# Differential attention: the second map's factor moves from VectorE to GpSimd, and every odd pair's output strips move from ScalarE to VectorE

## The diff under test

GpSimd makes the factor in two steps: dsum times -lambda, as soon as both exponentials are there, and then times VectorE's inverse. It does so for pair p + 3 right after it has stored rows in its frame p, and ahead of what else the frame holds. VectorE no longer makes the factor. Of the odd pairs, VectorE and not ScalarE copies the output strips from PSUM, at the start of its frame two pairs later.

```diff
+RATIO_AHEAD = 3
 ...
+            scaled = sem("scaled")
 ...
                 def _(pool):
+                    pool.sem_inc(coef_done, NP)
+                    pool.sem_inc(scaled, NP)
 ...
+                    def ratio(it, p):
+                        if absent(it, p):
+                            return
+                        it, p = place(it, p)
+                        pool.wait_ge(long_exped, credited(it, 2 * NP, 2 * p + 1))
+                        pool.wait_ge(short_exped, credited(it, 2 * NP, 2 * p + 1))
+                        to = coef[:, 2 * p:2 * p + 2]
+                        nc.gpsimd.tensor_tensor(to, both(dsum[head_of(p)][:, :, 0], p),
+                                                neg_lam.broadcast_to([P, 2]), ALU.mult).then_inc(scaled, 1)
+                        pool.wait_ge(scaled, credited(it, NP, p))
+                        pool.wait_ge(rec_done, credited(it, NP, p))
+                        nc.gpsimd.tensor_tensor(to, to, rec[:, 2 * p:2 * p + 2], ALU.mult).then_inc(coef_done, 1)
 ...
                             keep_rows(it, p)
+                            ratio(it, p + RATIO_AHEAD)
                             if p == 2:
                                 keep_d1(it, 0)
                             after(it, p)
 ...
+                    for p in range(RATIO_AHEAD):
+                        ratio(0, p)
                     iteration(0, lambda it, p: route(p))
 ...
+                def out_rows_odd(it, p):
+                    if absent(it, p):
+                        return
+                    it, p = place(it, p)
+                    nc.vector.wait_ge(pv_done, credited(it, NP, p))
+                    nc.vector.wait_ge(o_kept, credited(it, NP, p - 2))
+                    nc.vector.tensor_copy(Ob[p % 2][:], ob[:, 0:P + 2 * DH]).then_inc(o_out, 1)
 ...
                     def frame(it, p):            # ScalarE
                         exp_long(it, p + 3, 1)
-                        out_rows(it, p)
+                        if p % 2 == 0:
+                            out_rows(it, p)
                         exp_short(it, p + 3, 1)
 ...
-                def ratio(it, p):
-                    if absent(it, p):
-                        return
-                    it, p = place(it, p)
-                    nc.vector.wait_ge(rec_done, credited(it, NP, p))
-                    nc.vector.scalar_tensor_tensor(out=coef[:, 2 * p:2 * p + 2],
-                                                   in0=both(dsum[head_of(p)][:, :, 0], p), scalar=neg_lam,
-                                                   in1=rec[:, 2 * p:2 * p + 2], op0=ALU.mult, op1=ALU.mult
-                                                   ).then_inc(coef_done, 1)
 ...
-                    dve.sem_inc(coef_done, NP)
 ...
                     def frame(it, p):            # VectorE
+                        if p % 2 == 1:
+                            out_rows_odd(it, p - 2)
                         max_short(it, p + 1, 1)
                         max_long(it, p + 2, 0)
                         inverse(it, p + 1)
                         combine_short(it, p)
-                        ratio(it, p + 1)
                         max_short(it, p + 2, 0)
                         max_long(it, p + 2, 1)
                         combine_long(it, p + 1)
 
                     run_pairs(dve, 2, frame)
+                    out_rows_odd(NIT - 1, NP - 1)
```

## The program it belongs to

```python
attn = softmax(scores + causal)                  # 16 maps, scores = q k^T / sqrt(dh)
attn = attn[:, :nh] - attn[:, nh:] * lmbda       # the second map is taken off the first
out = einsum('bhqk,bhkd->bhqd', attn, v)
o = out * rsqrt(mean(out * out, over groups of 4) + 1e-6)
```

## The kernel as it stood

| | |
|---|---|
| median of 3 runs | 1027.17 us (1026.79 to 1027.37) |
| the profiled execution | 1019.26 us, span 1017.5 us |
| TensorE busy | 907.4 us (89%) |
| VectorE busy | 891.1 us (88%) |
| ScalarE busy | 768.8 us (76%) |
| GpSimd busy | 286.3 us (28%) |
| chain that ended last | PE 33%, DVE 22%, ACT 15%, issue 12% |
| ScalarE's copy to Ob, between 250 and 750 us | 113 times, 341 ns each |

### One profiled run, no edit

One profiled execution on the slowest core, in us unless ns is written; L12 is line 12 of the kernel. 1 busy time (PEld: TensorE's weight loads), 2 busy tenths in 40 slices (PEclk: granted clock), 3 DMA queues, 4 the chain that ended last, 5 costly groups with the idle time before them and its releaser, 6 DMA issues.

```text
span 1017.5 us, 24241 instructions
## 1 busy us (share of the span) xinstructions
PE 907.4 (89%) x6626; PEld 642.1 (63%) x6626; DVE 891.1 (88%) x1748; ACT 768.8 (76%) x2015; POOL 286.3 (28%) x483
## 2 busy tenths in 40 slices
PE   4999985889989899998889888998879999999987
PEld 3877773666666666666666666666646666656676
DVE  5778777999999999999999999999848888878848
ACT  3544445999999999999999999999935555564443
POOL 3000001323332332343200000001146666657510
PEclk9999996999999999999999999999989999999989
DMA  6988977485667758576676647465013333333269
GB/s 210 326 294 293 313 274 195 99 188 144 141 157 168 152 129 191 132 151 147 132 119 110 139 92 146 92 140 108 6 53 106 115 122 110 110 94 114 79 209 308
DMA packets 89649, 157.81 MB, mean 155 GB/s; under 512 B 19612, under 2 KB 48796, under 8 KB 89564
## 3 DMA queue, kind: packets, MB, share of 16 engines
q1 hardware_dynamic: 80544, 137.56, 52.7%
q0 software_dynamic: 9056, 19.67, 6.4%
HBM read 104.70 MB, written 52.49 MB: 154 GB/s over the span
## 4 chain that ended last, share of the span: by engine, by line
PE 33%; DVE 22%; ACT 15%; issue 12%; DMA 1%; ACTq 1%; DVEq 0%; SPq 0%; POOL 0%; POOLq 0%
PE bank L1450 12%; DVE Pr_long L1231 7%; DVE nmax L1181 7%; PE bank L1476 6%; PE bank L1011 5%; ACT Pr_long L1114 5%; ACT Pr_short L1128 5%; DVE nmax L1199 4%; ACT AT L1141 4%; PE bank L1052 2%; PE bank L1517 2%; PE bank L1436 2%; PE bank L1463 1%; PE bank L1013 1%; DVE nmax L1193 1%
## 5 line engine op out<-in xcount | busy, mean ns | idle before, releaser
L1181 DVE TENSOR_REDUCE nmax<-bank 128x1 f32<-128x1024 f32 (+3 forms) x256 | 260.4, 1017 | 5.8 <-PE bank L1013 5.8
L1114 ACT ACTIVATE Pr_long<-bank,nmax 128x1024 f32<-128x1024 f32 (+3 forms) x256 | 252.1, 985 | 9.9 <-DVE nmax L1181 9.7
L1141 ACT COPY AT<-bank 128x512 f32<-128x512 f32 (+3 forms) x384 | 177.2, 493 | 3.8 <-PE bank L1052 1.8
L1011 PE MATMUL bank<-Ks_first,Qs_first 128*128 128x512 f32 (+3 forms) x384 | 123.3, 411 | 28.5 <-ACT Pr_short L1128 18.8
L882 POOL COPY VO<-Ob 128x64 f32 (+1 forms) x128 | 30.2, 236 | 412.8 <-ACT Ob L1150 412.5
L1128 ACT ACTIVATE Pr_short<-bank,nmax 128x128 f32<-128x128 f32 (+3 forms) x256 | 138.4, 541 | 10.0 <-DVE nmax L1199 2.3
L1052 PE MATMUL bank<-ident,Pr_long 128*128 128x128 f32 x832 | 127.5, 280 | 18.4 <-DVE Pr_long L1231 18.3
L1450 PE MATMUL bank<-gu_sb,xsT 128*128 x288 | 137.4, 601 | 3.1 <-ACT xsT L1539 2.1
L1231 DVE SCALAR_TENSOR_TENSOR Pr_long<-Pr_long,coef 128x1024 f32<-128x1024 f32 (+3 forms) x128 | 137.7, 1076 | 0.0
L1011 PE MATMUL bank<-Ks_second,Qs_second 128*128 128x512 f32 (+3 forms) x384 | 119.2, 399 | 20.5 <-ACT Pr_short L1128 20.4
L1013 PE MATMUL bank<-maskb,identb 128*128 128x128 bf16 x512 | 117.7, 233 | 0.0
(11 more groups left out here) (171 smaller groups left out, 1614.0 us busy)
## 6 DMA issues: line engine op xcount, KB each, us to landing
q_parts<-PARTS SPq DMA_DIRECT2D x32, 512.0 KB, 3.5
k_parts<-PARTS SPq DMA_DIRECT2D x32, 512.0 KB, 4.5
Qs_first<-q_parts SPq DMA_DIRECT2D x64, 256.0 KB
Ks_first<-k_parts SPq DMA_DIRECT2D x64, 256.0 KB
Qs_second<-q_parts SPq DMA_DIRECT2D x64, 256.0 KB
Ks_second<-k_parts SPq DMA_DIRECT2D x64, 256.0 KB
X<-x SPq DMA_DIRECT2D x8, 512.0 KB, 5.9
xn_dram<-XN SPq DMA_DIRECT2D x8, 512.0 KB, 6.6
```

The costliest lines, as they stand in the source:

```text
L1011: nc.tensor.matmul(at[:, c0:c1], Qs[head][:, m, q * P:(q + 1) * P], Ks[head][:, m, c0:c1], start=True, stop=(c1 < N))
L1114: nc.scalar.activation(long_probs(p)[:, m, 0:N], long_slot[m][:, 0:N], ACT.Exp, bias=nmax[:, 4 * p + m:4 * p + m + 1], scale=1.0, accum_ou ...
L1141: nc.scalar.copy(AT[u % 6][:, 0:w], tb[u % BANKS][:, 0:w]).then_inc(unit_out, 1)
L1181: nc.vector.tensor_reduce(nmax[:, 4 * p + m:4 * p + m + 1], long_slot[m][:, 0:N], AX.X, ALU.max, negate=True).then_inc(long_maxed, 1)
```

## A guess before measuring

It took VectorE (98.7 of 100 us busy) and ScalarE (98.3) as both full in the attention loop. 1027.2 us + 12 for the late V copy - 5 for VectorE's relief gave 1034 us, range 1022 to 1042.

## Timing with the edit

Run time went up by 1.1%.

| | before | after |
|---|---|---|
| median | 1026.98 us (1026.1 to 1027.37, 4 runs) | 1036.34 us (1034.78 to 1041.02, 4 runs) |
| ratio | | 1.0106, 95% interval 1.008 to 1.0132 |
| profiled execution, span | 1019.26 us, 1017.5 us | 1041.02 us, 1039.3 us |

A forecast was written before the change was run, and what follows sets the result against it.

The forecast's parts named there:

- The late V copy: At a turn's end on GpSimd: factor ahead of sums delays V 1.0 us, next score 0.8 us; 15 turns, +12 us.
- VectorE's relief: In the attention loop: eight factors off VectorE, four PSUM copies on, net -0.4 to 0 us; credited 0.3 a turn, -5 us.
- the second half of the same step: ScalarE loses four 0.34 us copies a turn; in half those places its next exponential waits for VectorE's maximum after the copy.
- Elsewhere the factor has over a microsecond in hand: Away from the turn's end, the factor on GpSimd has over a microsecond before it is used; no cost was added.
- The other side: TensorE, 10% idle, catches up and absorbs the late V copy; freed work counts fully: -5 us, 1022 us; faster 0.22.

## Review

### Why the prediction was right in its time, and wrong in its terms

**What made the kernel slower.** The attention loop runs in turns of about 35.4 us. Three costs lengthen them. The largest is the late copy of V: GpSimd now waits for VectorE's inverse and makes the factor before it copies V for the next turn, and TensorE's value products, the next score and VectorE's next maximum come late in turn. With V copied ahead of the factor, the late turns (those in which GpSimd has no token ids to scatter) fell from 36.21 to 35.62 us. That is 0.59 us, and TensorE waits for V at 13 passages from one turn to the next: an estimate of 7.7 us, somewhat high, since TensorE's wait is 0.60 us or more in the late turns and about 0.50 in the others. The second cost acts in the eight turns in which GpSimd also scatters token ids: 36.78 us there against 36.21 in the late turns, 0.57 us, 4.6 us in all. The third is VectorE's own work: with V copied first, a late turn is still 0.24 us longer than the 35.38 of before, 3.4 us over 14 turns. Together 15.7 us, while one turn ahead of the first with scatters became 1.0 us shorter. In the profile the loop is 14.3 us longer, but between the medians there are 9.4 us (8.2 to 13.6 by the interval of the ratio); what lies behind the loop varied by up to 14 us between the profiles of this study, and the difference was not resolved.

**The late V copy: right as a mechanism, too large in size.** The prediction said that the factor, put ahead of the sums and the V copy, would hold up the copy by 1.0 us and the next score by 0.8 us in each of 15 turns, 12 us in all. In the late turns after the change, V starts 0.92 us later than before counted from the inverse, the score 0.55 us later, and the turn loses 0.59 us to it; where token ids are scattered, V starts 0.62 us later and the score 0.43. The mechanism is shown by the move of the V copy, which took the wait away; the term of 12 us comes to 7.7 at most.

**VectorE's relief: wrong in sign.** The prediction set eight factor instructions a turn, 1.8 us of records "of which part overlaps their neighbours", against four copies of 0.36 us, took the net for -0.4 to 0 us a turn, and credited -5 us. It did not work out how much overlaps. An engine's neighbouring records overlap, so what an instruction costs is how far it moves the start of the next one. Before, from the short combine over the factor to the next maximum:

```profile
402.05 0.73 DVE L1243 SCALAR_TENSOR_TENSOR Pr_short<-Pr_short,coef 128x512 f32<-128x512 f32 x1
402.69 0.21 DVE L1218 SCALAR_TENSOR_TENSOR coef<-dsum,lam_s,rec 128x2 f32<-128x2 f32 x1
402.82 0.68 DVE L1193 TENSOR_REDUCE nmax<-bank 128x2 f32<-128x512 f32 x1
```

and after, without the factor:

```profile
444.91 0.73 DVE L1264 SCALAR_TENSOR_TENSOR Pr_short<-Pr_short,coef 128x512 f32<-128x512 f32 x1
...
445.56 0.68 DVE L1225 TENSOR_REDUCE nmax<-bank 128x2 f32<-128x512 f32 x1
```

That is 0.77 us and 0.65 us: the factor was worth 0.12 us here. At the short block of 384 columns it was 0.14, at 256 it was 0.04 and at 128 nothing, 0.6 us a turn and not 1.8. The copy has a record of 0.35 us and moves the next start by 0.26:

```profile
433.85 0.35 DVE L1181 COPY Ob<-bank 128x192 f32<-128x192 f32 x1
434.11 0.55 DVE L1231 TENSOR_REDUCE nmax<-bank 128x1 f32<-128x384 f32 x1
...
434.70 0.58 ACT L1150 ACTIVATE Pr_short<-bank,nmax 128x384 f32<-128x384 f32 x1 [0.72 <-DVE nmax L1231]
```

Four of them are 1.0 us a turn. So VectorE got 0.4 us more work by start-to-start spacing, and the turn grew by 0.24. The last line bears on the second half of the same step, and here the prediction was right: ScalarE's next exponential waits 0.72 us for the maximum behind the copy. With the strip copies moved alone, VectorE was busy for 99.5% of the late turns, ScalarE's busy share fell from 98.3% to 94.6%, and the kernel took 1040.39 us against 1028.09, so ScalarE's relief gained nothing that shows. With only the factor moved and V copied first, a late turn gained 0.20 us.

**"Elsewhere the factor has over a microsecond in hand": it left out what stands behind the factor.** Where GpSimd scatters token ids, the factor pushes the scatters to later places among VectorE's combines of the two maps. Two kinds of delay were seen. A scatter that begins inside a long combine takes 1.5 to 2.0 us and not 1.0, and where VectorE's next maximum did not follow the combine at once, it started only about 0.1 us after the scatter's end, 0.9 us late. A scatter that begins together with the combine of 1024 columns takes its usual 1.0 us, but VectorE's next maximum starts 0.4 us late. With V copied first and the same eight scatters of a turn given one to each frame (GpSimd's work for one pair), the turns with scatters fell from 37.01 to 35.84 us and the kernel from a ratio of 1.0146 to 1.0044. In the change as made the stretched scatters are there too (mean of 56 scatters 1185 ns against 1026 before). Most of its 0.57 us is the second kind, in all eight of these turns:

```profile
428.50 0.97 POOL L977 DMA_INDIRECT ids_dram<-xs_first,sort_slot  x1 [0.30 <-issue]
428.51 1.27 DVE L1252 SCALAR_TENSOR_TENSOR Pr_long<-Pr_long,coef 128x1024 f32<-128x1024 f32 x1
...
430.09 0.96 DVE L1213 TENSOR_REDUCE nmax<-bank 128x1 f32<-128x768 f32 x1 [0.31 <-PE bank L1035]
```

The first kind cost it 0.8 us or so in the first two of the eight turns only. The scatters were not spread with the V copy in its own place, so for the change as made this cost is read from the places in its trace and not from a run that takes it away. The parts do not add up one by one either: with the factor moved alone the kernel took 1045.91 us, a ratio of 1.0167, more than with both parts.

**Why the time came out right.** 12 us for the V copy was 4 us too much, -5 us for VectorE was 8 us too little, and the scatters' 4.6 us were missing. The prediction summed up 7 us; the loop grew by 14.3 us in the profile, and the medians gave 9.4. That the forecast lies close to the medians is luck: its errors of opposite sign met only in part, and the rest is the unresolved difference between the loop and the medians. **The other side** was that TensorE catches up and absorbs the late copy. It did so for about a third at most: in the late turns V comes 0.92 us later and 0.59 us of it reach the turn, TensorE waiting 0.60 us for V and VectorE 0.62 us for the score that follows.

### What to carry to other kernels

Before an instruction goes to an idle engine, write down what stands behind it in that engine's order, and who waits for that: here GpSimd was two thirds idle in the loop, and the factor that it took over held up a copy and shifted scatters, which cost more than the factor was worth. Price an instruction on a full engine by how far it moves the next start, with and without it, and not by its record: 0.23 us of record were worth 0.0 to 0.14 us. And where a change moves the time in several ways, compare single turns of the loop, with and without the suspected neighbour (turns with and without scatters, halves with and without the V copy), since the whole time of the kernel with V copied first hid a gain of 0.6 us in every late turn behind a loss in the sorting ones.

### What the runs showed of the hardware

An indirect DMA that GpSimd issues while VectorE combines two SBUF operands is held up: leaving a kernel's first scatter aside, it ended 0.83 to 0.86 us after a combine of 512 columns or more, whatever of the combine was left (a scatter begun 0.1 us into a combine of 1.27 us took 2.03, one begun 0.35 us into a combine of 1.01 us took 1.50). One that begins before the combine takes 1.0 us, and the combine is not longer for it. The border lies between 0.07 and 0.08 us: with the factor moved alone, seven scatters began 0.05 to 0.07 us into the combine of 1024 columns and took 0.96 to 0.97 us, and the combine took 1.31 to 1.32 and not 1.27. By the Trainium skill, SBUF — State Buffer, section "SBUF: two separate sides", a port pair that VectorE and GpSimd share is locked for a whole instruction, also by a VectorE instruction with two SBUF inputs against a GpSimd one that reads SBUF, and the loser blocks fully. The scatters begun inside a combine agree with this. The other way round the traces differ: a combine that began 0.5 us after a scatter, in its midst, took its usual 1.27 us in the kernel before, and the measurement decides.

VectorE's next instruction after such a combine was held too, and this one reads only PSUM: behind a stretched scatter it started 0.06 to 0.17 us after the scatter's end although its score had been there for 0.9 us. It was not held where it could start at once behind the combine, nor in most turns of the change as made, where it started about 0.2 us behind it, in the midst of a scatter. Where a scatter began within 0.07 us of the start of a combine of 1024 columns, it started 0.30 to 0.42 us after the combine, with the scatter already over, and 0.08 us before the combine's record ends where there was no scatter. That section has only instructions with two SBUF inputs or in a two-port mode contend, so by it this maximum would not wait; the measured delays of 0.9 and 0.4 us decide. What holds it is not shown by a record; that both waits go from these two places when the scatters are given one to a frame is shown by that run.
